# Thought weights and columns split by truncation, their first two bfloat16 parts read in place

## The diff under test

Before, a part is a rounded bfloat16 copy, made by ScalarE, and the remainder is written in place of the raw weights. After it, the first part is the upper half of each fp32 word, read where it lies through a view with a step of two bfloat16 elements; GpSimd subtracts it and writes the remainder to a tile of its own, the second part is the upper half of that, and only the third is a packed bfloat16 tile. The columns are split in the same way in one fp32 tile of three parts. The 16 ScalarE conversions, the second GELU of each step, one subtraction of each split of a column and the separate u are gone.

```diff
             def take_first(q):
 
                 w, piece = piece_at(q)
-                pool.wait_ge(first_made, q + 1)
-                if q >= PARTED:
-                    pool.wait_ge(sums_made, 2 * (q - PARTED + 1))
-                pool.tensor_tensor(w.rest[:, piece], w.rest[:, piece], w.parts[0][:, piece], ALU.subtract).then_inc(rest_made, 1)
+                (sh.thought_down if q >= PARTED else sh.thought_up).wait(pool)
+                pool.tensor_tensor(w.rest[:, piece], w.raw[:, piece], upper(w.raw[:, piece]), ALU.subtract).then_inc(rest_made, 1)
 
             def make_third(q):
 
                 w, piece = piece_at(q)
                 pool.wait_ge(rest_made, q + 1)
-                pool.wait_ge(second_made, q + 1)
-                pool.tensor_tensor(w.parts[2][:, piece], w.rest[:, piece], w.parts[1][:, piece], ALU.subtract).then_inc(third_made, 1)
+                pool.tensor_tensor(w.third[:, piece], w.rest[:, piece], upper(w.rest[:, piece]), ALU.subtract).then_inc(third_made, 1)
...
-                if n == 0:
-                    sh.thought_up.wait(act)
                 if n == SUMS_FROM:
                     sh.thought_down.wait(act)
-                if n < 2 * PARTED:
-                    w, piece = piece_at(n)
-                    act.activation(w.parts[0][:, piece], w.rest[:, piece], ACT.Copy).then_inc(first_made, 1)
                 if SUMS_FROM <= n < SUMS_FROM + HO:
                     c = n - SUMS_FROM
                     act.activation((acc, soft)[c // MC][:, c % MC, :], th.d2_w[:, c, :], ACT.Identity, accum_out=th.d2_mean[:, c:c + 1]).then_inc(sums_made, 1)
-                if SECOND_FROM <= n:
-                    w, piece = piece_at(n - SECOND_FROM)
-                    act.wait_ge(rest_made, n - SECOND_FROM + 1)
-                    act.activation(w.parts[1][:, piece], w.rest[:, piece], ACT.Copy).then_inc(second_made, 1)
             act.wait_ge(z_kept, 2)
             for part in HALVES:
...
-            split_column(v, link, th.beta, th.beta_parts, th.beta_rest[:, :]).then_inc(beta_split, 1)
+            split_column(v, link, th.beta_parts).then_inc(beta_split, 1)
             v.wait_ge(dt_in_mm, 1)
             v.tensor_copy(dt_in[:, :], psum[:, DT_IN, 0:TOK]).then_inc(dt_in_ready, 1)
...
+    w.beta, w.beta_parts = w.small[:, w.col["pn_b"]], w.plain("f_beta_parts", [P, KC, 3])
     w.BIAS = 5
     return w
+
+
+def upper(t):
+
+    return t.bitcast(BF16)[..., 1::2]
...
     def __init__(self, group, name, raw, k, n):
         self.n = k * n
         flat = lambda t: t[:, :, :].rearrange("p k n -> p (k n)")
-        tiles = [group.plain(f"{name}_part{i}", [P, k, n], BF16) for i in range(3)]
-        self.rest = flat(raw)
-        self.tiles, self.parts = tiles, [flat(t) for t in tiles]
+        rest, third = group.plain(f"{name}_rest", [P, k, n]), group.plain(f"{name}_third", [P, k, n], BF16)
+        self.raw, self.rest, self.third = flat(raw), flat(rest), flat(third)
+        self.tiles = [upper(raw[:, :, :]), upper(rest[:, :, :]), third]
...
             for i, part in enumerate(w.tiles):
-                mm = pe.matmul(out[:, m, :], part[:, k, m * P:(m + 1) * P], column[:, k, :],
+                mm = pe.matmul(out[:, m, :], part[:, k, m * P:(m + 1) * P], upper(column[:, k, :]),
                                start=k == 0 and i == 0, stop=k == n_in - 1 and i == 2)
     return mm
...
-def split_column(v, link, full, parts, rest):
-
-    link.mark(v.tensor_tensor(rest, full, parts[:, :, 0], ALU.subtract))
-    link(v.tensor_tensor(parts[:, :, 1], full, parts[:, :, 0], ALU.subtract))
-    return v.tensor_tensor(parts[:, :, 2], rest, parts[:, :, 1], ALU.subtract)
+def split_column(v, link, column):
+
+    link(v.tensor_tensor(column[:, :, 1], column[:, :, 0], upper(column[:, :, 0:1])[:, :, 0], ALU.subtract))
+    return v.tensor_tensor(column[:, :, 2], column[:, :, 1], upper(column[:, :, 1:2])[:, :, 0], ALU.subtract)
...
         rs, other_rs = two_rs[:, 0:1], two_rs[:, 1:2]
         agg_bias, down = sb("f_agg_bias", [P, KC]), sb("f_down", [P, KC])
-        pre, hid, hid_rest, dots = (sb("f_" + n, [P, HC]) for n in ("pre", "hid", "hid_rest", "dots"))
-        hid_parts = sb("f_hid_parts", [P, HC, 3], BF16)
+        pre, dots = sb("f_pre", [P, HC]), sb("f_dots", [P, HC])
+        hid_parts = sb("f_hid_parts", [P, HC, 3])
+        hid = hid_parts[:, :, 0]
...
                 act.wait_ge(pre_ready, i + 1)
-                act.activation(hid[:, :], pre[:, :], ACT.Gelu).then_inc(gelu_done, 1)
-                act.activation(hid_parts[:, :, 0], pre[:, :], ACT.Gelu).then_inc(gelu_done, 1)
+                act.activation(hid, pre[:, :], ACT.Gelu).then_inc(gelu_done, 1)
             act.wait_ge(gate_mm, NT)
             act.activation(gate[:, :, :].rearrange("p t n -> p (t n)"), psum[:, GATE, :], ACT.Sigmoid).then_inc(gate_ready, 1)
...
             for i in range(K_STEPS):
                 squares()
-                link.mark(v.tensor_tensor(u[:, :], cen[:, :], vec("pn_g"), ALU.mult))
                 link(v.tensor_tensor(u_parts[:, :, 0], cen[:, :], vec("pn_g"), ALU.mult))
-                split_column(v, link, u[:, :], u_parts, u_rest[:, :]).then_inc(u_ready, 1)
+                split_column(v, link, u_parts).then_inc(u_ready, 1)
                 link.mark(v.tensor_tensor(biased[:, :], cen[:, :], a.d2_bias[:, :], ALU.add))
...
                                        op0=ALU.mult, op1=ALU.add).then_inc(pre_ready, 1)
-                v.wait_ge(gelu_done, 2 * i + 2)
-                v.scalar_tensor_tensor(out=dots[:, :], in0=hid[:, :], scalar=1.0, in1=a.d2_mean[:, :],
+                v.wait_ge(gelu_done, i + 1)
+                v.scalar_tensor_tensor(out=dots[:, :], in0=hid, scalar=1.0, in1=a.d2_mean[:, :],
                                        op0=ALU.mult, op1=ALU.mult, accum_out=dot[:, :]).then_inc(dot_ready, 1)
-                split_column(v, link, hid[:, :], hid_parts, hid_rest[:, :]).then_inc(hid_ready, 1)
+                split_column(v, link, hid_parts).then_inc(hid_ready, 1)
                 v.wait_ge(means_mm, i + 1)
                 link.mark(v.tensor_tensor(biased[:, :], biased[:, :], step_mean.broadcast_to([P, KC]), ALU.subtract))
                 link.mark(v.tensor_tensor(mean[:, :], mean[:, :], step_mean, ALU.add))
```

More of the change, by code:

```diff
@@ L378, in stage_mamba @@
         resets_made, z_kept, c_mm = s("m_resets_made"), s("m_z_kept"), s("m_c_mm")
-        first_made, rest_made, second_made, third_made = (s("m_" + n) for n in (
-            "first_made", "rest_made", "second_made", "third_made"))
+        rest_made, third_made = s("m_rest_made"), s("m_third_made")
         sh.kv_hi_made, ctx_hi_made, ctx_lo_made = (s("m_" + n) for n in ("kv_hi_made", "ctx_hi_made", "ctx_lo_made"))
@@ L397, in piece_at @@
             return (th.d1, th.d2)[i], slice(j * cut, (j + 1) * cut)
-        SUMS_FROM, REST_FROM, SECOND_FROM, THIRD_FROM = 4, 4, 8, 12
+        SUMS_FROM, REST_FROM, THIRD_FROM = 4, 4, 12
         DECAY, Y, BC, DT_IN, Z, C = 0, MC, MC, MC + 1, MC + 2, MC + 2
@@ L924, in ahead_thought @@
     w.d2_bias_mean = w.plain("f_d2_bias_mean", [P, 1])
-    w.beta, w.beta_parts, w.beta_rest = w.small[:, w.col["pn_b"]], w.plain("f_beta_parts", [P, KC, 3], BF16), w.plain("f_beta_rest", [P, KC])
+    w.beta, w.beta_parts = w.small[:, w.col["pn_b"]], w.plain("f_beta_parts", [P, KC, 3])
     w.BIAS = 5
     return w
+def upper(t):
+    return t.bitcast(BF16)[..., 1::2]
 class Triple:
@@ L1114, in stage_thought @@
         thought = sb("f_thought", [P, KC])
-        cen, sq, u, biased = (sb("f_" + n, [P, KC]) for n in ("cen", "sq", "u", "biased"))
+        cen, sq, biased = (sb("f_" + n, [P, KC]) for n in ("cen", "sq", "biased"))
         last_and_beta = sb("f_last_and_beta", [P, KC, 2])
-        u_rest, u_parts = sb("f_u_rest", [P, KC]), sb("f_u_parts", [P, KC, 3], BF16)
+        u_parts = sb("f_u_parts", [P, KC, 3])
         sq_sum, thought_sum, mean, dot = (sb("f_" + n, [P, 1]) for n in ("sq_sum", "thought_sum", "mean", "dot"))
```

## The computation

```python
x_norm = layer_norm(x, in_gamma, in_beta)
thought = x_norm[:, -1, :] @ agg_w + agg_b
for _ in range(4):                      # K_STEPS
    t = layer_norm(thought, pn_gamma, pn_beta)
    t = gelu(t @ d1_w + d1_b)           # d1_w: 256 x 1024
    thought = thought + (t @ d2_w + d2_b)   # d2_w: 1024 x 256
broadcast = (thought @ bc_w + bc_b)[:, None, :]
out = x + sigmoid(x @ gate_w + gate_b) * broadcast
return layer_norm(out, out_gamma, out_beta)
```

## Where the time went without the edit

| what | value |
|---|---|
| measured time, median (range) | 419.43 us (419.23 to 419.89) |
| span of the profiled execution, slowest core | 417.0 us |
| PE, DVE, ACT, POOL busy | 353.7, 285.8, 241.7, 178.1 us |
| mean granted TensorE clock of that core | 0.910 |
| scan loop and its sides, 36 to 92 us: DVE, ACT, POOL busy | 53.27, 32.38, 44.88 us |
| third thought step, 125.8 to 131 us: PE busy, granted clock | 5.20 us, 0.50 |

### One profiled run, no edit

The page is one execution under the profiler, slowest core; times in us unless marked ns, Lnnn a source line. Parts: engine busy times, 40 slices in busy tenths (PEclk is TensorE's granted clock), DMA queues, the critical chain, the costliest instruction groups (busy, mean ns, idle before and its releaser), DMA issues. The chain is left out here.

```text
span 417.0 us, 6808 instructions; the slowest of 8 cores (413.2 to 417.0 us)
## 1 busy us (share of the span) xinstructions
PE 353.7 (85%) x2298; PEld 274.1 (66%) x2298; DVE 285.8 (69%) x770; ACT 241.7 (58%) x548; POOL 178.1 (43%) x152
## 2 busy tenths in 40 slices
PE   6929777899799359686997979899999799999993
PEld 5613222488587238575886878788887488978772
DVE  1589999977766636999498687755467885425313
ACT  2897877313201046955668758968726588982230
POOL 0079999626000033494977675684202532000000
PEclk9988999999755559898899989999989999999998
DMA  7698600019800024612463935445008860000000
GB/s 162 181 260 199 214 0 1 0 28 311 292 2 4 0 77 135 148 51 75 47 159 100 179 112 117 95 115 100 21 2 254 237 134 3 0 2 2 0 1 13
DMA packets 27879, 39.92 MB, mean 96 GB/s; under 512 B 16076, under 2 KB 17900, under 8 KB 26733
## 3 DMA queue, kind: packets, MB, share of 16 engines
q1 hardware_dynamic: 27845, 39.49, 36.3%
HBM read 37.70 MB, written 0.21 MB: 91 GB/s over the span
## 5 line engine op out<-in xcount | busy, mean ns | idle before, releaser
L1892 DVE SCALAR_TENSOR_TENSOR s_acc<-psum,s_conv,s_acc 128x255 f32<-128x255 f32 (+2 forms) x96 | 38.8, 473 | 15.0 <-ACT s_acc L1708 14.8
L409 POOL TENSOR_TENSOR m_drive<-m_dtu,m_b_all 128x1024 f32<-128x1024 f32 x15 | 36.2, 2419 | 22.2 <-DVE m_dtu L662 22.2
L535 PE MATMUL psum<-m_read,ident 128*128 128x512 f32 x64 | 33.2, 646 | 13.1 <-DVE m_read L686 13.1
L675 DVE TENSOR_TENSOR_SCAN m_state<-psum,m_drive 128x1024 f32<-128x1024 f32 x16 | 36.5, 2281 | 0.6 <-ACT psum L601 0.6
L1638 PE MATMUL psum<-s_ring_out,s_yg 128*128 128x256 f32 x128 | 33.5, 409 | 3.5 <-DVE s_yg L1947 3.5
L601 ACT ACTIVATE psum<-m_dt,m_a 128x255 f32<-128x255 f32 x64 | 26.6, 462 | 9.7 <-DVE m_state L675 9.7
L1638 PEld LDWEIGHTS psum<-s_ring_out,s_yg 128*128 128x128 f32 x128 | 25.1, 204 | 7.4 <-issue 4.1
L535 PEld LDWEIGHTS psum<-m_read,ident 128*128 128x128 f32 x64 | 11.4, 197 | 27.6 <-DVE m_read L686 18.9
L1708 ACT ACTIVATE s_acc<-psum,s_conv 128x256 f32<-128x256 f32 x32 | 16.2, 558 | 14.8 <-PE psum L167 8.8
L1845 POOL TENSOR_TENSOR s_sq_sum<-s_sq_sum,s_sq 128x512 f32<-128x512 f32 x15 | 21.4, 1425 | 7.6 <-ACT s_sq L1762 7.4
L1556 PE MATMUL psum<-x_feat,s_ring_in 128*128 128x256 f32 x96 | 24.3, 398 | 0.0
(11 more groups left out here) (389 smaller groups left out, 1063.1 us busy)
## 6 DMA issues: line engine op xcount, KB each, us to landing
s_ring_in<-in_s_w_in SPq DMA_DIRECT2D x32, 256.0 KB, 3.7
x_w_gu<-in_x_w_gu SPq DMA_DIRECT2D x1, 4224.0 KB
s_ring_out<-in_s_w_out SPq DMA_DIRECT2D x16, 256.0 KB, 4.2
x_w_dn<-in_x_w_dn SPq DMA_DIRECT2D x1, 2112.0 KB
f_d_w<-in_f_d_w SPq DMA_DIRECT2D x2, 1024.0 KB, 10.8
m_b_all<-m_bc_dram SPq DMA_DIRECT2D x4, 512.0 KB, 7.0
s_w_bc<-in_s_w_bc SPq DMA_DIRECT2D x1, 2048.0 KB, 9.3
a_w_q<-in_a_w_q SPq DMA_DIRECT2D x1, 2048.0 KB, 15.3
```

The lines of the kernel that those rows point to most:

```text
L409: return eng.tensor_tensor(drive[:, n % SLOTS, :, :], dtu[:, :, :], b_all[:, n, :].unsqueeze(1).broadcast_to([P, MC, TOK]), ALU.mult)
L535: mm = pe.matmul(psum[:, Y + h, :], sh.ident[:, :], read[:, n % 2, part, :].rearrange("p m n -> p (m n)"), start=False, stop=n == MS - 1, ...
L675: v.tensor_tensor_scan(flat(state, n % SLOTS), decay, flat(drive, n % SLOTS), 0.0, ALU.mult, ALU.add).then_inc(scan_done, 1)
L1892: ins = v.scalar_tensor_tensor(out=dst[:, f, back:SEQ], in0=bank(b)[:, f, 0:SEQ - back], scalar=k.conv[:, row, SK - 1 - back:SK - back], i ...
```

## Timing with the edit

New time over old: 0.9974, so close to no change.

The changed kernel took 418.61 us (median of 20 runs), the kernel before 419.46 us (median of 20 runs): 0.85 us less by the medians. The ratio, taken over the fast runs alone, is 0.9974, with a 95% interval of 0.9963 to 0.9986; one run of the changed kernel, 448.94 us with four cores at a granted clock of 0.76 to 0.77, is left out of it. Times 419.46 us, that is a gain of 1.1 us, between 0.6 and 1.6 us.

The account below looks back on a forecast made before the run. The prediction took VectorE's scans to pace the loop and half-clock TensorE the thought steps. No loop gain and 0.3 us from the thought stage gave 419.4 - 0.3 = 419.1 us, range 418.2 to 421.5.

Parts of the forecast that it names:

- the side of cost: Weight loads in the thought stage: same pace expected; fast rate lost, one chance in six; mild slowdown, one in eight.
- the likeliest case: Whole kernel: 419.4 - 0.3 = 419.1 us, inside 0.2% of before; chance of same 0.50.
- The scan loop, booked at nothing: Scan loop: 16 ScalarE conversions (9.8 us) leave, but none stands ahead of a VectorE scan, so no gain.
- The second GELU and the split of hid: Thought steps: GELU (0.20 us) and one 0.16 us subtraction per split leave from beside the path, since TensorE sets the pace.
- The first step, booked at 0.3 us: Thought stage: only the first step has less TensorE work beside VectorE's; estimated gain 0.3 us.
- TensorE sets the steps, so VectorE's savings are lost: Thought steps: TensorE, at half clock, is busy all 5.20 us of the stretch read, so VectorE savings mostly do not count.
- The upper bound in the forecast, 2.7 us: All four thought steps giving back GELU, two subtractions and the spare multiply: 4 x (0.20 + 3 x 0.16) us.
- Strided loads of weights at the same pace: Thought products: 48 loads, 32 ns each, expected to keep that pace when two of three parts are read as every second bfloat16.
- The feared 24 us: Strided weight loads lose the fast rate: 8 products x 32 loads x 0.093 us, time about 443 us; one chance in six.

## Looking back

### Why the prediction was right on the side of cost and short on the gain

The forecast was 419.1 us, most likely no change beyond 0.2%. The kernel came out at 418.61 us, with a ratio of 0.9974 to before (0.9963 to 0.9986): slightly faster than the likeliest case, inside the stated range of 418.2 to 421.5 us. The main cause is two kinds of short delay that went away, and neither is a matter of how fast the parts are read in place. One ScalarE conversion stood ahead of the second scan (0.57 us). And two VectorE operations in the split of u, the column of the up product, each delayed that product by 0.07 to 0.08 us in every thought step; in three of the four steps this reached the down product (0.15 + 0.14 + 0.14 us). Together they are 1.00 us of a measured 1.1 (0.6 to 1.6) us.

- **The scan loop, booked at nothing: wrong.** The prediction took VectorE's idle time of 0.6 us ahead of 16 scans for a negligible remainder, and said that none of the 16 conversions stands ahead of a scan. One did. The row said so: "0.6 <-ACT psum L601 0.6" was a single wait, of the second scan for the decays of state 1, and the conversion of state 0, 0.62 us long, lay directly ahead of those decays. With the eight conversions of first parts moved by one state and nothing else changed, the first to last scan took 48.74 us in place of 49.26; with only that one conversion put back into the changed kernel, it took 49.26 again. The other 15 conversions, 9.2 us of ScalarE's time, are worth nothing that shows.
- **The second GELU and the split of hid, the column of the down product, booked at nothing but for the first step: right for the other three.** There the split of hid ended 0.38, 0.59 and 0.23 us ahead of the down product's first load already before the change: TensorE sets that part. With the second GELU put back into the changed kernel, the four steps from the up to the down reduction took 2.95, 3.28, 3.49 and 3.27 us, against 2.93, 3.28, 3.49 and 3.27 without it.
- **The first step, booked at 0.3 us: the reason held in part, the size was off.** It gained 0.15 us. Before the change the down product's load there began only 0.05 us behind the split of hid (115.39 and 115.34 us), so VectorE's chain did set it, as the forecast had it; but TensorE's queue would have let it begin only about 0.02 us earlier (3.23 us in place of 3.25 from the up product's first load to the down product's, with the GELU and the subtraction out and u as long as before). The 0.15 us needed the GELU and a subtraction out of VectorE's chain and the shorter u ahead of TensorE's queue: with u's two operations put back, the step took 3.08 us as before. That u alone would not have been enough is read from the traces and was not run.
- **TensorE sets the steps, so VectorE's savings are lost: right for hid, wrong for u.** The prediction read one half of one step, found TensorE busy, and did not follow it back to what had started it. In the first three steps TensorE's queue begins with the up product, and that waits for the last operation of u's split: its first load came 0.04 to 0.05 us after it. What shortens u is carried by TensorE through the gate products to the down product. With a spare multiply and a spare subtraction put back into u's split, the steps took 3.08, 3.42, 3.63 and 3.27 us, all as before the change. In the last step the queue itself is late: the up product's first load came 0.10 us after u's split before and 0.24 us after, so u's 0.15 us is lost.
- **The price of an operation.** The upper bound in the forecast, 2.7 us, counted each removed subtraction with its duration, 0.16 us, and the GELU with 0.20 us. VectorE's operations that do not depend on each other started 0.07 to 0.08 us apart, so one removed is worth that; the second GELU lengthened VectorE's wait by 0.10 us (0.38 in place of 0.28).
- **Strided loads of weights at the same pace: right.** The median load is 104 ns in place, 104 ns packed, 104 ns in the kernel before. The feared 24 us, for a loss of the fast rate, did not come. With the loads in place and only u's two operations put back, all four steps took the time of before, so reading in place costs nothing in whole steps either. The Trainium skill, page "TensorE: Matmul & The Clock Gate", section "Weight-path perf modes", lists strided reads among the patterns of the fast weight load; the trace agrees for a step of two bfloat16 elements.

The forecast's gain, 0.3 us, was thus under a third of the 1.00 us that the traces show. That the time and the range held all the same is no proof of the sum: every term was small beside the range of 3.3 us. What the forecast had right for its reason is the side of cost, and the split of hid in three of the four steps.

### What to carry to other kernels

A wait of 0.6 us in a row of 16 is not noise when it falls once: ask which instance waits and what stands ahead of it on the releasing engine. Such a wait may be removed by moving one operation, without the rewrite; here eight conversions moved by one state gave the loop's whole gain. And an engine that is busy for all of a step still has a start: follow it back to what released its first instruction, because there the savings of another engine can count in full. Where two paths end within 0.02 us of each other, as in the first step here, a run that puts one thing back shows that it is needed, not that it is enough.

### What the runs showed of the hardware that was not expected

- GpSimd's subtractions over 128 x 512 became faster when their second operand changed from a packed bfloat16 tile to the upper halves of fp32 words. The groups of the kernel after (min/median/max ns):

```profile
L454 POOL TENSOR_TENSOR f_d_rest<-f_d_w x8: 1029/1030/1037, 35.9 to 59.1; 128x512 f32<-128x512 f32 x8
L460 POOL TENSOR_TENSOR f_d_third<-f_d_rest x8: 1033/1034/1038, 62.4 to 76.3; 128x512 bf16<-128x512 f32 x8
```

  and of the kernel before:

```profile
L457 POOL TENSOR_TENSOR f_d_w<-f_d_w,f_d_part x8: 1144/1148/1156, 34.1 to 59.0; 128x512 f32<-128x512 f32 x8
L464 POOL TENSOR_TENSOR f_d_part<-f_d_w,f_d_part x8: 1146/1155/1156, 62.4 to 77.2; 128x512 bf16<-128x512 f32 x8
```

  That is about 0.12 us on each of 16. The stride, the write to another tile and the number of tiles read changed together, and which of them does it was not tried. GpSimd was not what the scans waited for.

- After an fp32 product whose stationary operand has one row, the next load of 128 rows began later than after one with 128 rows, at the same half clock. Kernel before, step 1:

```profile
120.79 1.22 PE L1149 MATMUL psum<-x_tok,ident 128*128 128x256 f32 x2
...
121.38 0.76 PEld L971 LDWEIGHTS psum<-f_dot,ones 128*128 128x128 f32 x2
```

  It is 0.59 us from the product's start to the load here, and 1.14 us in step 2, where the product L1151 with the one row stands in its place (started at 127.22, load at 128.36). The dot had been ready for 0.26 and 0.73 us. The matmul of the dot, which is what the rest waits for, differed less: it began 1.01 us (121.80) and 1.14 us after the product's start. A one-row product also stands ahead of step 3's sum of squares, whose load started at 131.30, 1.14 us after that product's start at 130.16; u's split ended only at 131.44, and the up product's load came at 131.54. That is how u's gain is lost in step 3. It was read from the traces and not tried alone.

- In three of the eight cores of the kernel before, the sixth scan came 0.5 to 1.15 us late. On these cores VectorE's read-out ahead of it waited for a product of TensorE (first fence, core 5), and TensorE was at half clock. The second fence is the busy time of core 5 from 36 to 40 us, the third that of the slowest core, which had full clock there and no such wait; the granted clock is the third figure from the end, 0.50 and 1.00.

```profile
41.13 1.22 DVE L686 TENSOR_TENSOR m_read<-m_state,psum 128x1024 f32<-128x1024 f32 x1 [1.04 <-PE psum L495]
```

```profile
36.00:40.00 4.00, 4.00 (x6) 1.28 (x5) 4.00 (x3) 2.75 (x9) 4.00 (x3) 0.50 0.95 248
```

```profile
36.00:40.00 4.00, 4.00 (x10) 1.35 (x8) 4.00 (x3) 2.83 (x9) 4.00 (x3) 1.00 1.01 320
```

  The changed kernel's profiled run had none of these waits, but the runs with one conversion back and with the GELU back had one such late scan on three cores each, and the run with the conversions moved by one state on one core (0.5 to 0.9 us). Over the six profiled kernels the two go together on every core: on the ten cores with the late scan the mean granted clock from 34 to 40 us was 0.50 to 0.58, on the 38 others 0.73 to 1.00. They come and go from core to core, and no part of the gain is ascribed to them.
